# A two-network GNN kernel on one core: one GpSimd normalisation round per half for both norms, the GpSimd transfers in equal portions, and the convolution groups two halves later

## The chip, the cores and the metric

The kernel runs on one core of a Trainium2 chip. The metric is device time in microseconds (us); each kernel is run several times and the median is given. A profiled execution gives the rows of the trace: what each engine ran, for how long, and which wait ended last.

TensorE does matrix products and transpositions into PSUM, VectorE (DVE) and ScalarE (ACT) do elementwise work. GpSimd (POOL) does two things here: tiny arithmetic for the layer norms, and the indirect transfers (a gather or a scatter of 128 rows by an index column). SyncE (SP) issues the ordinary DMAs.

## The reference

There are 50,000 nodes with 128 features and 12,500 edges sorted by target. The first network is two graph convolutions with self loops, then a sigmoid, a residual and a layer norm. The second runs four gated (GRU) levels over the same graph, then a residual and a layer norm.

```python
h = gcn_conv(x, W1, b1, src, dst, n); h = gcn_conv(h, W2, b2, src, dst, n)
x = layernorm(x + sigmoid(h))
y = x
for l in range(4):
    m = y @ weight[l]
    agg = segment_sum(m[src], dst)
    y = gru_cell(agg, y, w_ih, w_hh, b_ih, b_hh)
out = layernorm(x + y + x)          # (y + node_embed) + residual, node_embed = x
```

Most nodes are no edge's target. For them both convolutions are one product and all four levels are dense, with agg = 0.

## The kernel before, in words

**Dense stage.** The nodes are cut into D = 49 batches of 1024 rows. A loop `for d in range(D + 2)` stands in each engine's program; one pass is called a half. In half d the engines do two of four levels of batch d (steps 0 and 2) and two of batch d-1 (steps 1 and 3), and prepare batch d+1. Each step is a reset gate, a candidate and an update gate: matrix products on TensorE, `reset`, `tanh`, `update` on ScalarE, and `gates_in`, `moved`, `gated`, `new_state` on VectorE. All engines run their instructions in the written order and meet through semaphores.

**The two norms of a batch.** VectorE takes statistics (`stats`) and combines them (`aggr`). GpSimd then makes the reciprocal deviation and the shift in four small instructions, called a round here (`rstd`: add epsilon, negate the mean, raise to the power -0.5, multiply). ScalarE applies them: `norm1(d+1)` in half d gives the input of batch d+1, from which the next half starts; `norm2` gives finished output rows, which SyncE stores (`store_out`). A batch has 8 blocks of 128 rows, so each round works on 128x8 elements. Before, every half has a round for norm 1 and a separate one for norm 2.

**The convolution's edges.** The 12,500 edges are 98 blocks of 128 (NT = 98), in NC = 13 groups of 8 blocks (the last has 2). Up to that point GpSimd issues 98 scatters of a record per edge (`rec_scatter`), then for each group 24 gathers: 8 of source rows (`first_rows`), 8 of target rows (`first_own`), 8 of records (`first_record`). These 392 transfers are called the first transfers here.

- `hop1(d)` names the group whose first hop is done in half d; before, groups 0 to 12 sit in halves 6 to 18, and GpSimd fetches each two halves earlier. In the half ahead of it, ScalarE scales the group's rows (`messages`, `own_rows`) and TensorE turns them (`first_turned`, signal `m_filled`).
- `hop2(d, part)` does the second hop, one group every two halves, from half H2 = 20. Its gathers (`second_rows`) read table tz.
- A group's buffer is one of two. So `first_rows(i)` waits for `m_filled` of group i-2, and `first_own(i)` for `xdd_ready` (the end of `own_rows`) of group i-2.

**Order on GpSimd before.** In a half with a group: 4 gathers, round for norm 1, 8 gathers, round for norm 2, 12 gathers. In half 19, the 8 gathers of the first second-hop group stand ahead of the round for norm 1.

**Edge stage.** After the 51 halves, four levels over 25 groups of the edges' targets follow. The change does not touch it, except for one wait on the output stores.

Of the kernel before, what the change touches and what calls it, by code (L numbers as in the profile page):

```python
# [5 lines left out]
def gcn_resnorm_ggnn_resnorm(  # L6
# [76 lines left out]
    H1 = 6  # L83
    H2 = H1 + NC + 1
    assert H2 + 2 * NC + 2 <= D

    def hop1(d):

        return d - H1 if 0 <= d - H1 < NC else None
# [7 lines left out]
    with ctx:  # L97
# [90 lines left out]
        vO = [sb(f"vO{i}", [P, JD, P]) for i in range(2)]  # L188
# [21 lines left out]
        class Norm:  # L210
            def __init__(self, tag):
                self.st = sb("st" + tag, [P, JD, 6])
                self.ag = sb("ag" + tag, [P, JD, 2])
                self.rs = sb("rs" + tag, [P, JD])
                self.nm = sb("nm" + tag, [P, JD])
                self.stats = sem("stats_ready_" + tag)
                self.aggr = sem("aggr_ready_" + tag)
                self.rstd = sem("rstd_ready_" + tag)
                self.nmr = sem("nmr_ready_" + tag)

        ln1, ln2, lnG = Norm("1"), Norm("2"), Norm("G")
# [64 lines left out]
        st_out = [sem("st_out0"), sem("st_out1")]  # L286
# [87 lines left out]
        def _(sp):  # L374
# [18 lines left out]
            def store_out(e):  # L393
                sp.wait_ge(o_ready, e + 1)
                if e == 1:
                    sp.wait_ge(st_out[0], 16)
                sp.dma_start(node_rows(out, e), vO[e % 2][:, :, :]).then_inc(st_out[e % 2], 16)
# [34 lines left out]
            for d in range(D + 2):  # L432
# [28 lines left out]
                if 0 <= d - 3:  # L461
                    store_out(d - 3)
# [12 lines left out]
                if d + 1 < D:  # L475
                    store_xn(d + 1)
                if 1 <= d <= D:
                    store_rows(d, 3)
# [20 lines left out]
            for a in range(2):  # L499
                sp.wait_ge(st_out[a], 16 * ((D + 1 - a) // 2))  # L500
# [3 lines left out]
        def _(pool):  # L504
# [6 lines left out]
            def rstd(ln, n, count, normed, before):  # L511

                pool.wait_ge(ln.aggr, n + 1)
                if before > 0:
                    pool.wait_ge(normed, before)
                nc.gpsimd.tensor_scalar(ln.rs[:, 0:count], ln.ag[:, 0:count, 1], EPS, None, ALU.add).then_inc(ln.rstd, 1)  # L516
                nc.gpsimd.tensor_scalar(ln.nm[:, 0:count], ln.ag[:, 0:count, 0], -1.0, None, ALU.mult)
                pool.wait_ge(ln.rstd, 2 * n + 1)
                nc.gpsimd.tensor_tensor(ln.rs[:, 0:count], ln.rs[:, 0:count], mhalf[:, 0:count], ALU.pow).then_inc(ln.rstd, 1)  # L519
                pool.wait_ge(ln.rstd, 2 * n + 2)  # L520
                nc.gpsimd.tensor_tensor(ln.nm[:, 0:count], ln.nm[:, 0:count], ln.rs[:, 0:count], ALU.mult).then_inc(ln.nmr, 1)  # L521
# [9 lines left out]
            def rec_scatter(batch):  # L531

                first, end = batch * BATCH, (batch + 1) * BATCH
                if batch >= 2:
                    pool.wait_ge(s_recsc[batch % 2], 16 * BATCH * (batch // 2))
                for t in range(first, end):
                    nc.gpsimd.indirect_dma_start(
                        out=rec[:, :], out_offset=bass.IndirectOffsetOnAxis(ap=scatI[:, t:t + 1], axis=0),
                        in_=recrow[:, t, :], in_offset=None, bounds_check=N - 1, oob_is_err=False).then_inc(s_recsc[batch % 2], 16)

            def first_rows(i, j0, j1):
                if j0 == 0:
                    pool.wait_ge(m_filled, max(i - 1, 0))
                gather(xsA[i % 2], x[:, :], srcI, i * JC + j0, max(min(j1, blocks_c(i)) - j0, 0), g_xs[i % 2], j0)

            def first_own(i, j0, j1):
                if j0 == 0:
                    pool.wait_ge(st_xd[i % 2], 16 * (i // 2))
                    pool.wait_ge(xdd_ready, max(i - 1, 0))
                gather(xdA[i % 2], x[:, :], dstI, i * JC + j0, max(min(j1, blocks_c(i)) - j0, 0), g_xd[i % 2], j0)  # L550

            def first_record(i):
                if i == 0:
                    for a in range(2):
                        pool.wait_ge(s_recsc[a], 16 * NT // 2)
                gather(recS, rec[:, :], srcI, i * JC, blocks_c(i), s_recg[i % 2], i * JC)
# [12 lines left out]
            rstd(ln1, 0, JD, xn_ready, 0)  # L569
# [3 lines left out]
            rec_scatter(0)  # L573
            for d in range(D + 2):
                i = hop1(d + 2)

                k = hop2(d + 3, 0)
                if d == 0:
                    rec_scatter(1)
                if i is not None:  # L580
                    first_rows(i, 0, 4)
                n = hop2(d + 1, 0)
                if n is not None:
                    second_rows(n, 7 if n else 0, JC)
                if d + 1 < D:
                    rstd(ln1, d + 1, JD, xn_ready, d + 1)
                if d < 4:
                    rec_scatter(3 * d + 2)
                    rec_scatter(3 * d + 3)
                if i is not None:  # L590
                    first_rows(i, 4, JC)
                    first_own(i, 0, 4)
                if k:
                    second_rows(k, 0, 2)
                n = hop2(d + 2, 0)
                if n:
                    second_rows(n, 4, 6)
                if d >= 2:
                    rstd(ln2, d - 2, JD, o_ready, d - 2)
                if d < 4:  # L600
                    rec_scatter(3 * d + 4)
                if i is not None:
                    first_own(i, 4, JC)
                    first_record(i)
# [4 lines left out]
                n = hop2(d, 1)  # L609
                if n is not None:  # L610
                    rstd(lnG, n, blocks_c(n), xn0_ready, n)

            def scatter(g):
                pool.wait_ge(oE_ready, g + 1)
                if g == 0:
                    for a in range(2):
                        pool.wait_ge(st_out[a], 16 * ((D + 1 - a) // 2))
# [328 lines left out]
        def _(act):  # L946
# [52 lines left out]
            def norm1(e, part):  # L999
                if part == 0:  # L1000
                    act.wait_ge(ln1.nmr, e + 1)
# [32 lines left out]
            def norm_g(i, part):  # L1034
                n = blocks_c(i)
                if part == 0:
                    act.wait_ge(lnG.nmr, i + 1)
# [19 lines left out]
            for d in range(D + 2):  # L1057
# [22 lines left out]
                if d >= 3:  # L1080
                    norm2(d - 3, 0)
                    norm2(d - 3, 1)
# [38 lines left out]
                if even:  # L1121
                    tanh(d, 2)

# [77 lines left out]
        def _(dve):  # L1201
# [41 lines left out]
            def aggr(ln, n, count):  # L1243
                dve.wait_ge(ln.stats, n + 1)
                if n:
                    dve.wait_ge(ln.nmr, n)
# [48 lines left out]
            def residual(e):  # L1295
# [3 lines left out]
                if e >= 2:  # L1299
                    dve.wait_ge(st_out[e % 2], 16 * (e // 2))  # L1300
                V.scalar_tensor_tensor(out=flat(vO[e % 2][:, :, :]), in0=flat(xf[:, :, :]), scalar=2.0, in1=MU[:, :],
# [145 lines left out]
            aggr(ln1, 0, JD)  # L1447
            edges_degrees()
            edges_columns()
            for d in range(D + 2):  # L1450
# [21 lines left out]
                if d + 1 < D:  # L1472
                    aggr(ln1, d + 1, JD)
# [13 lines left out]
                if d >= 2:  # L1487
                    dve.wait_ge(v_ready, d - 1)
                    stats(ln2, d - 2, vO[d % 2], 0, JD, JD)
# [16 lines left out]
                if d >= 2:  # L1506
                    aggr(ln2, d - 2, JD)
# [13 lines left out]
                if i is not None:  # L1521
                    aggr(lnG, i, blocks_c(i))
# [7 lines left out]
                if d == H1 + NC - 2:  # L1530
# [116 lines left out]
```

## Time and profile before

| what | value |
|---|---|
| median of 3 runs | 2537.37 us (2536.89 to 2538.13) |
| the profiled execution's own time | 2536.58 us |
| its span in the trace | 2534.8 us |
| PE busy | 2226.6 us (88%) |
| DVE busy | 1968.5 us (78%) |
| ACT busy | 1643.6 us (65%) |
| POOL busy | 1485.1 us (59%) |

The span runs from the first to the last instruction in the trace; the profiled execution's own time is 1.8 us longer. Shares are averages over stages that differ, so the slices of the page and windows between two rounds say more than the totals.

### The profile page before, as it was taken

What the parts mean: (1) busy time and instruction counts of PE and PEld (TensorE: products, weight loads), DVE (VectorE), ACT (ScalarE), POOL (GpSimd) and SP (SyncE); (2) the same over time, 40 slices, a digit from 0 to 9 for tenths busy, and PEclk for the clock granted to TensorE, in tenths of its full rate; (3) what the DMA queues carried; (4) which work ended last, traced back from release to release, by engine and by line L of the source; (5) the groups of instructions that cost most, each with busy time, mean ns of one, the idle gap of its engine ahead of it and who ended that gap; (6) DMA issues with size and microseconds to landing.
All of it is one profiled execution on the core that took longest, in us unless ns stands there. A gap on an engine that the chain in (4) does not pass through costs nothing.

```text
span 2534.8 us, 28250 instructions
## 1 busy us (share of the span) xinstructions
PE 2226.6 (88%) x8198; PEld 1209.1 (48%) x8198; DVE 1968.5 (78%) x3862; ACT 1643.6 (65%) x2495; POOL 1485.1 (59%) x1433
## 2 busy tenths in 40 slices
PE   5987888888899899999999999996897997989771
PEld 3443554545455455555555555553454554544330
DVE  3666686877789799999999999986575775768762
ACT  2666766767677688888888888885343443434542
POOL 3788888888861544444555442220773755737776
PEclk8999898989999999999999999998898998999985
DMA  4223454544443344444444444322231322323221
GB/s 118 92 84 121 130 162 127 168 129 138 148 141 130 128 147 153 160 153 154 159 164 155 151 157 142 137 102 92 81 95 54 91 81 70 95 71 80 70 75 45
DMA packets 213228, 301.10 MB, mean 119 GB/s; under 512 B 28644, under 2 KB 156378, under 8 KB 212818
## 3 DMA queue, kind: packets, MB, share of 16 engines
q1 hardware_dynamic: 181714, 248.91, 29.8%
q0 software_dynamic: 31360, 50.38, 7.7%
q8 instruction: 67, 1.10, 0.2%
q14 instruction: 87, 0.71, 0.1%
HBM read 120.10 MB, written 180.36 MB: 119 GB/s over the span
## 4 chain that ended last, share of the span: by engine, by line
PE 50%; POOL 6%; ACT 4%; issue 4%; DVE 4%; DMA 1%; POOLq 0%; DVEq 0%; ACTq 0%
PE pU L674 22%; PE pM L656 4%; PE pU L920 3%; POOL out_dram L620 3%; PE pU L921 3%; PE pU L928 3%; PE pU L936 3%; PE pU L935 3%; PE pM L933 3%; PE pM L668 2%; PE pM L650 2%; PE pG L650 2%; POOL xs L507 1%; PE pU L656 1%; POOL xd L507 1%
## 5 line engine op out<-in xcount | busy, mean ns | idle before, releaser
L674 PE MATMUL pU<-hT,whT 128*128 128x512 f32 x1764 | 855.6, 620 | 117.7 <-ACT zS L948 97.6
L674 PEld LDWEIGHTS pU<-hT,whT 128*128 128x128 f32 x1764 | 323.4, 197 | 461.3 <-issue 384.5
L948 ACT ACTIVATE rS<-pU,brz 128x1024 f32<-128x1024 f32 (+2 forms) x296 | 286.3, 967 | 278.9 <-PE pU L921 208.5
L516 POOL TENSOR_SCALAR rs<-ag 128x8 f32<-128x8 f32 x98 | 56.5, 577 | 570.9 <-DVE ag L1248 568.5
L1266 DVE SCALAR_TENSOR_TENSOR rS<-pU,b,rS 128x1024 f32<-128x1024 f32 x196 | 249.8, 1274 | 84.9 <-ACT rS L948 55.9
L948 ACT ACTIVATE zS<-pU,brz 128x1024 f32<-128x1024 f32 (+2 forms) x296 | 284.1, 960 | 41.8 <-PE pU L674 24.7
L1275 DVE TENSOR_TENSOR dS<-hT,rS 128x1024 f32<-128x1024 f32 x147 | 178.8, 1216 | 133.9 <-ACT rS L961 133.4
L507 POOL DMA_INDIRECT xd<-tx,idxX x196 | 197.6, 1008 | 130.1 <-issue 92.9
L674 PE MATMUL pU<-x1T,whT 128*128 128x512 f32 x588 | 270.9, 593 | 0.0
L961 ACT ACTIVATE rS<-rS,b 128x1024 f32<-128x1024 f32 x196 | 224.4, 1145 | 51.5 <-DVE rS L1266 50.9
L507 POOL DMA_INDIRECT xs<-tx,idxX x196 | 198.2, 1011 | 95.3 <-issue 58.2
L1282 DVE TENSOR_TENSOR dS<-dS,zS 128x1024 f32<-128x1024 f32 x196 | 238.5, 1217 | 14.4 <-DVE dS L1275 0.5
L1293 DVE TENSOR_TENSOR hT<-dS,rS 128x1024 f32<-128x1024 f32 x196 | 239.1, 1220 | 3.4
L656 PEld LDWEIGHTS pM<-ident,hT 128*128 128x128 f32 x1568 | 181.0, 141 | 99.8 <-issue 55.2
L1006 ACT ACTIVATE xn<-z,nm,rs 128x128 f32<-128x128 f32 x392 | 160.5, 483 | 91.2 <-POOL nm L521 91.2
L656 PE MATMUL pM<-ident,hT 128*128 128x128 f32 x1568 | 206.5, 275 | 7.6 <-DVE hT L1293 7.5
L1178 ACT ACTIVATE rS<-rS,b 128x512 f32<-128x512 f32 (+1 forms) x100 | 71.3, 713 | 188.8 <-DVE rS L1600 188.8
L1022 ACT ACTIVATE stg<-pM 128x1024 f32<-128x1024 f32 x147 | 149.1, 1014 | 66.9 <-PE pM L656 66.9
L1596 DVE SCALAR_TENSOR_TENSOR rS<-pU,b,rS 128x512 f32<-128x512 f32 (+1 forms) x100 | 73.9, 739 | 141.2 <-PE pU L928 138.5
L519 POOL TENSOR_TENSOR rs<-rs,mhalf 128x8 f32<-128x8 f32 x98 | 173.6, 1772 | 0.0
L1029 ACT ACTIVATE vO<-vO,nm,rs 128x128 f32<-128x128 f32 x392 | 156.0, 492 | 16.9 <-POOL nm L521 16.9
L674 PEld LDWEIGHTS pU<-x1T,whT 128*128 128x128 f32 x588 | 103.7, 191 | 90.0 <-issue 89.4
(189 smaller groups left out, 4103.0 us busy)
## 6 DMA issues: line engine op xcount, KB each, us to landing
tx<-stg SPq DMA_DIRECT2D x147, 512.0 KB, 2.8
xr<-in_x_dram SPq DMA_DIRECT2D x49, 512.0 KB, 3.7
tx<-xn SPq DMA_DIRECT2D x49, 512.0 KB, 2.7
xf<-tx SPq DMA_DIRECT2D x49, 512.0 KB, 4.4
out_dram<-vO SPq DMA_DIRECT2D x49, 512.0 KB, 5.3
tx<-stg SPq DMA_DIRECT2D x72, 256.0 KB, 2.3
xd_d<-hE SPq DMA_DIRECT2D x12, 512.0 KB, 4.6
tz<-zs SPq DMA_DIRECT2D x12, 512.0 KB, 3.3
```

The source lines that it names most:

```text
L507: nc.gpsimd.indirect_dma_start(out=buf[:, to + j, :], out_offset=None, in_=table, in_offset=bass.IndirectOffsetOnAxis(ap=ix[:, t + j:t + j ...
L519: nc.gpsimd.tensor_tensor(ln.rs[:, 0:count], ln.rs[:, 0:count], mhalf[:, 0:count], ALU.pow).then_inc(ln.rstd, 1)
L656: ins = nc.tensor.transpose(to[:, j * P:(j + 1) * P], cols[:, j * P:(j + 1) * P], ident[:, :])
L674: ins = nc.tensor.matmul(to[:, b * 512:(b + 1) * 512], whT[:, c * P:(c + 1) * P], h[:, b * 512:(b + 1) * 512], start=True, stop=True)
L948: return nc.scalar.activation(to, of, ACT.Sigmoid, bias=bias)
L961: nc.scalar.activation(rS[s % 2][:, :], rS[s % 2][:, :], ACT.Tanh, bias=b3[:, 0, 2:3]).then_inc(tanh_ready, 1)
L1006: ins = nc.scalar.activation(xn[:, j, :], z1[:, j, :], ACT.Identity, scale=ln1.rs[:, j:j + 1], bias=ln1.nm[:, j:j + 1])
L1029: ins = nc.scalar.activation(v[:, j, :], v[:, j, :], ACT.Identity, scale=ln2.rs[:, j:j + 1], bias=ln2.nm[:, j:j + 1])
L1266: V.scalar_tensor_tensor(out=rS[s % 2][:, :], in0=U[1 - s % 2][:, :], scalar=b3[:, 1, 2:3], in1=rS[s % 2][:, :], op0=ALU.add, op1=ALU.mult ...
L1275: V.tensor_tensor(dS[:, :], (x1T if k == 0 else hT[e % 2])[:, :], rS[s % 2][:, :], ALU.subtract).then_inc(diff_ready, 1)
L1282: V.tensor_tensor(dS[:, :], dS[:, :], zS[s % 2][:, :], ALU.mult).then_inc(gated_ready, 1)
L1293: V.tensor_tensor(hT[e % 2][:, :], dS[:, :], rS[s % 2][:, :], ALU.add).then_inc(h_ready, 1)
```

## The change

1. The rounds of both norms become one. `norms(d+1)` in half d treats norm 1 of batch d+1 and norm 2 of batch d-3 together, in tiles that hold both (agP, rsP, nmP: 16 columns, of which ln1 and ln2 are halves). Norm 2 is therefore applied a half later (`norm2(d-4)` in half d instead of `norm2(d-3)`), its tile vO has 3 buffers instead of 2, and the output store moves with it. VectorE's `aggr` of norm 2 in half d now waits for the round of the same half, since the round reads what it overwrites.
2. The 392 first transfers become one sequence, `transfers(first, end)`: 10 ahead of half 0, then 21 in every half, 5 of them ahead of the round and 16 behind it, through half 18.
3. The first-hop groups sit in halves 7 to 12 and 14 to 20 (`FIRST`), and H2 becomes 22. The second hop's gathers stand behind the round, the first group's too.

```diff
-    H1 = 6
-    H2 = H1 + NC + 1
-    assert H2 + 2 * NC + 2 <= D
+    FIRST = {7 + i + (i + 1) // 7: i for i in range(NC)}
+    H2 = max(FIRST) + 2
+    assert H2 + 2 * (NC - 1) + 4 <= D + 1
...
-        vO = [sb(f"vO{i}", [P, JD, P]) for i in range(2)]
+        vO = [sb(f"vO{i}", [P, JD, P]) for i in range(3)]
...
-                if 0 <= d - 3:
-                    store_out(d - 3)
+                e = d - 4 if d < D else d - 3
+                if e >= 0:
+                    store_out(e)
...
+            def rstd(ag, rs, nm, c0, c1, n, eps_ready, rstd_ready, nmr_ready):
+
+                nc.gpsimd.tensor_scalar(rs[:, c0:c1], ag[:, c0:c1, 1], EPS, None, ALU.add).then_inc(eps_ready, 1)
+                nc.gpsimd.tensor_scalar(nm[:, c0:c1], ag[:, c0:c1, 0], -1.0, None, ALU.mult)
+                pool.wait_ge(eps_ready, n + 1)
+                nc.gpsimd.tensor_tensor(rs[:, c0:c1], rs[:, c0:c1], mhalf[:, c0:c1], ALU.pow).then_inc(rstd_ready, 1)
+                pool.wait_ge(rstd_ready, n + 1)
+                nc.gpsimd.tensor_tensor(nm[:, c0:c1], nm[:, c0:c1], rs[:, c0:c1], ALU.mult).then_inc(nmr_ready, 1)
+
+            def norms(c):
+
+                if c < D:
+                    pool.wait_ge(ln1.aggr, c + 1)
+                if c >= 4:
+                    pool.wait_ge(ln2.aggr, c - 3)
+                if c:
+                    pool.wait_ge(xn_ready, min(c, D))
+                if c >= 5:
+                    pool.wait_ge(o_ready, c - 4)
+                rstd(agP, rsP, nmP, 0 if c < D else JD, 2 * JD if c >= 4 else JD, c, eps_P, rstd_P, nmr_P)
...
+            def transfers(first, end):
+
+                for n in range(first, min(end, 4 * NT)):
+                    if n < NT:
+                        rec_scatter(n)
+                        continue
+                    i, at = divmod(n - NT, 3 * JC)
+                    kind, j = divmod(at, blocks_c(i))
+                    if kind == 0:
+                        first_rows(i, j)
+                    elif kind == 1:
+                        first_own(i, j)
+                    else:
+                        first_record(i, j)
...
-            rec_scatter(0)
+            EACH, AHEAD, START = 21, 5, 10
+            transfers(0, START)
             for d in range(D + 2):
...
+                k, n, m = hop2(d + 3, 0), hop2(d + 2, 0), hop2(d + 1, 0)
+                at = START + d * EACH
+                transfers(at, at + AHEAD)
+                if m:
+                    second_rows(m, 7, JC)
+                if d < D:
+                    norms(d + 1)
+                transfers(at + AHEAD, at + EACH)
+                if m == 0:
+                    second_rows(m, 0, JC)
...
-                    act.wait_ge(ln2.nmr, e + 1)
-                v = vO[e % 2]
+                    act.wait_ge(nmr_P, e + 5)
+                v = vO[e % 3]
...
-                    aggr(ln2, d - 2, JD)
+                    aggr(ln2, d - 2, JD, nmr_P, d + 2)
```

Three places show how rows move. The first is GpSimd's order in a half with a first-hop group (hE holds the gathered rows, recS the records). Before:

```order
L507 DMA hE<-in_x_dram,srcI 128x128 [waits m_filled]
L507 DMA hE<-in_x_dram,srcI 128x128 x3
L516 TENSOR_SCALAR rs1<-ag1 128x8 [waits xn_ready,aggr_ready_1]
L517 TENSOR_SCALAR nm1<-ag1 128x8
L519 TENSOR_TENSOR rs1<-rs1,mhalf 128x8 [waits rstd_ready_1]
L521 TENSOR_TENSOR nm1<-nm1,rs1 128x8 [waits rstd_ready_1]
L507 DMA hE<-in_x_dram,srcI 128x128 x4
L507 DMA hE<-in_x_dram,dstI 128x128 [waits xdd_ready,st_xd1]
L507 DMA hE<-in_x_dram,dstI 128x128 x3
L516 TENSOR_SCALAR rs2<-ag2 128x8 [waits o_ready,aggr_ready_2]
...
L507 DMA hE<-in_x_dram,dstI 128x128 x4
L507 DMA recS<-rec,srcI 128x2 x8
```

Now, in half 13 (the round is the one for half 14, and the gather that waits for m_filled is the first of group 8):

```order
L515 DMA recS<-rec,srcI 128x2 x6
L521 TENSOR_SCALAR rsP<-agP 128x16 [waits xn_ready,o_ready,aggr_ready_2,aggr_ready_1]
L522 TENSOR_SCALAR nmP<-agP 128x16
L524 TENSOR_TENSOR rsP<-rsP,mhalf 128x16 [waits eps_ready_P]
L526 TENSOR_TENSOR nmP<-nmP,rsP 128x16 [waits rstd_ready_P]
L515 DMA recS<-rec,srcI 128x2 x2
L515 DMA hE<-in_x_dram,srcI 128x128 [waits m_filled]
L515 DMA hE<-in_x_dram,srcI 128x128 x7
L515 DMA hE<-in_x_dram,dstI 128x128 [waits xdd_ready,st_xd0]
```

The second round between the gathers is gone and the remaining one is twice as wide. A group's first gather no longer has a fixed place in the half: it stood at the half's start, and here it stands 2 transfers behind the round. It comes 5 transfers behind the round for groups 2 and 9. For groups 3 to 7 and 10 to 12 it comes 8 or more behind the round, or ahead of the next one, and groups 0 and 1 have no earlier group in their buffer.

The second place is GpSimd at the first gathers of the second hop (half 19 before; xs and mT hold the rows). Before:

```order
L507 DMA xs<-tz,idxZ 128x128 [waits zD_filled,st_zD,m2_filled,st_zs,s_idx]
L507 DMA xs<-tz,idxZ 128x128 x7
L516 TENSOR_SCALAR rs1<-ag1 128x8 [waits xn_ready,aggr_ready_1]
L517 TENSOR_SCALAR nm1<-ag1 128x8
L519 TENSOR_TENSOR rs1<-rs1,mhalf 128x8 [waits rstd_ready_1]
L521 TENSOR_TENSOR nm1<-nm1,rs1 128x8 [waits rstd_ready_1]
```

Now, in half 21:

```order
L521 TENSOR_SCALAR rsP<-agP 128x16 [waits xn_ready,o_ready,aggr_ready_2,aggr_ready_1]
L522 TENSOR_SCALAR nmP<-agP 128x16
L524 TENSOR_TENSOR rsP<-rsP,mhalf 128x16 [waits eps_ready_P]
L526 TENSOR_TENSOR nmP<-nmP,rsP 128x16 [waits rstd_ready_P]
L515 DMA xs<-tz,idxZ 128x128 [waits zD_filled,st_zD,m2_filled,st_zs,s_idx]
L515 DMA xs<-tz,idxZ 128x128 x7
```

The round, which ScalarE's `norm1` needs for the next half, moved ahead of these eight gathers and of their wait for the stored tables.

The third place is VectorE in a half with a group, at `aggr` of norm 2. Before:

```order
L1395 SCALAR_TENSOR_TENSOR zD<-pG,recrow,c_bc 128x128 x7
L1248 BN_AGGR ag<-st 128x2 [waits nmr_ready_2,stats_ready_2]
L1248 BN_AGGR ag<-st 128x2 x7
L1266 SCALAR_TENSOR_TENSOR rS<-pU,b,rS 128x1024 [waits n_filled,r_ready]
L1275 TENSOR_TENSOR dS<-hT,rS 128x1024 [waits h_ready,tanh_ready]
```

Now:

```order
L1424 SCALAR_TENSOR_TENSOR zD<-pG,recrow,c_bc 128x128 x7
L1277 BN_AGGR agP<-st 128x2 [waits nmr_ready_P,stats_ready_2]
L1277 BN_AGGR agP<-st 128x2 x7
L1295 SCALAR_TENSOR_TENSOR rS<-pU,b,rS 128x1024 [waits n_filled,r_ready]
L1304 TENSOR_TENSOR dS<-hT,rS 128x1024 [waits h_ready,tanh_ready]
```

The order stays; the wait is now for the common round of this half, where it was for the round of norm 2 of the half before.

## Rows read from the trace of the kernel before

**Rows 1.** The page: busy time by engine, and tenths in 40 slices of 63.4 us.

```profile
PE 2226.6 (88%) x8198; PEld 1209.1 (48%) x8198; DVE 1968.5 (78%) x3862; ACT 1643.6 (65%) x2495; POOL 1485.1 (59%) x1433
...
PE   5987888888899899999999999996897997989771
...
POOL 3788888888861544444555442220773755737776
```

**Rows 2.** Timeline of POOL, 579 to 626 us: start, duration, idle before in brackets.

```profile
585.59 1.88 POOL L507 DMA_INDIRECT recS<-rec,srcI  x1 [0.31 <-issue]
...
597.48 0.94 POOL L507 DMA_INDIRECT hE<-in_x_dram,srcI  x1 [0.30 <-issue]
598.50 0.77 POOL L516 TENSOR_SCALAR rs<-ag 128x8 f32<-128x8 f32 x1
...
600.56 2.73 POOL L519 TENSOR_TENSOR rs<-rs,mhalf 128x8 f32<-128x8 f32 x1
...
603.74 1.07 POOL L507 DMA_INDIRECT hE<-in_x_dram,srcI  x1 [0.16 <-issue]
...
614.39 0.26 POOL L516 TENSOR_SCALAR rs<-ag 128x8 f32<-128x8 f32 x1
...
617.06 1.07 POOL L507 DMA_INDIRECT hE<-in_x_dram,dstI  x1 [0.16 <-issue]
```

**Rows 3.** Windows between starts of norm 1's rounds: length, busy time, PE clock.

```profile
60.30:94.90 34.60, 29.56 (x93) 15.22 (x94) 19.45 (x31) 18.74 (x23) 27.73 (x26) 0.85 0.24 77
94.90:129.00 34.10, 30.91 (x109) 16.05 (x108) 23.80 (x42) 21.93 (x26) 27.29 (x25) 0.95 0.29 94
...
598.50:642.90 44.40, 38.18 (x158) 22.42 (x158) 33.53 (x63) 30.33 (x51) 36.91 (x33) 0.92 0.45 143
759.80:795.60 35.80, 34.50 (x143) 19.15 (x142) 33.82 (x70) 26.98 (x40) 5.60 (x9) 1.00 0.38 126
795.60:837.20 41.60, 38.20 (x143) 19.98 (x141) 37.83 (x78) 29.45 (x39) 15.50 (x17) 1.00 0.41 141
...
1202.90:1233.70 30.80, 30.29 (x120) 16.48 (x118) 30.52 (x76) 27.29 (x39) 16.90 (x17) 1.00 0.49 161
...
1661.70:1691.00 29.30, 29.17 (x109) 15.40 (x108) 25.73 (x51) 25.26 (x35) 5.58 (x8) 1.00 0.31 108
```

**Rows 4.** Timelines of ACT, PE and DVE beside the POOL rows, 594 to 623 us.

```profile
603.61 1.65 ACT L1006 ACTIVATE xn<-z,nm,rs 128x128 f32<-128x128 f32 x4 [6.34 <-POOL nm L521]
...
621.78 1.27 ACT L983 ACTIVATE hE<-hE,recrow 128x128 f32<-128x128 f32 x4
...
610.85 1.91 PE L650 MATMUL pG<-ident,hE 128*128 128x128 f32 x8
...
603.74 0.63 DVE L1248 BATCH_NORM_AGGREGATE ag<-st 128x2 f32<-128x6 f32 x8
...
610.94 1.23 DVE L1275 TENSOR_TENSOR dS<-hT,rS 128x1024 f32<-128x1024 f32 x1 [5.40 <-ACT rS L961]
```

**Rows 5.** The line of the power, L519: duration in ns, minimum, median, maximum.

```profile
L519 POOL TENSOR_TENSOR rs<-rs,mhalf x98: 1663/1676/2745, 36.6 to 1774.1; 128x8 f32<-128x8 f32 x98
L519 POOL TENSOR_TENSOR rsG<-rsG,mhalf x13: 712/2727/2728, 918.5 to 1652.2; 128x8 f32<-128x8 f32 x12, 128x2 f32<-128x2 f32 x1
```

**Rows 6.** Timeline of POOL: norm 1's rounds 1, 19 and 23, by their first instruction.

```profile
60.34 0.70 POOL L516 TENSOR_SCALAR rs<-ag 128x8 f32<-128x8 f32 x1
...
795.56 1.13 POOL L516 TENSOR_SCALAR rs<-ag 128x8 f32<-128x8 f32 x1 [18.39 <-DVE ag L1248]
...
926.49 1.12 POOL L516 TENSOR_SCALAR rs<-ag 128x8 f32<-128x8 f32 x1 [4.95 <-DVE ag L1248]
```

**Rows 7.** Timelines of POOL and ACT in a second-hop half, 1175 to 1185 us.

```profile
1175.41 0.26 POOL L521 TENSOR_TENSOR nm<-nm,rs 128x8 f32<-128x8 f32 x1
...
1183.76 0.25 POOL L516 TENSOR_SCALAR rs<-ag 128x8 f32<-128x8 f32 x1 [4.64 <-DVE ag L1248]
...
1178.69 1.64 ACT L1006 ACTIVATE xn<-z,nm,rs 128x128 f32<-128x128 f32 x4
```

More of the change, by code:

```diff
@@ L285, in gcn_resnorm_ggnn_resnorm @@
         o_ready = sem("o_ready")
-        st_out = [sem("st_out0"), sem("st_out1")]
+        st_out = [sem(f"st_out{i}") for i in range(3)]
         g_xs = [sem("g_xs0"), sem("g_xs1")]
@@ L497, in _ @@
                                      stE[q % 2][:, 0:blocks_e(g), :]).then_inc(st_edge[q % 2], 16)
-            for a in range(2):
-                sp.wait_ge(st_out[a], 16 * ((D + 1 - a) // 2))
+            for a in range(3):
+                sp.wait_ge(st_out[a], 16 * ((D + 2 - a) // 3))
             sp.wait_ge(s_scat, 16 * NT)
@@ L529, in _, with rec_scatter @@
                                     base=0, pattern=[[-1, P]], channel_multiplier=1).then_inc(s_const, 1)
-            def rec_scatter(batch):
-                first, end = batch * BATCH, (batch + 1) * BATCH
-                if batch >= 2:
+            def rec_scatter(t):
+                batch = t // BATCH
+                if t % BATCH == 0 and batch >= 2:
                     pool.wait_ge(s_recsc[batch % 2], 16 * BATCH * (batch // 2))
[L536 to L539, printed above, removed]
@@ L541, in first_rows @@
-            def first_rows(i, j0, j1):
-                if j0 == 0:
+                nc.gpsimd.indirect_dma_start(
+                    out=rec[:, :], out_offset=bass.IndirectOffsetOnAxis(ap=scatI[:, t:t + 1], axis=0),
+                    in_=recrow[:, t, :], in_offset=None, bounds_check=N - 1, oob_is_err=False).then_inc(s_recsc[batch % 2], 16)
+            def first_rows(i, j):
+                if j == 0:
                     pool.wait_ge(m_filled, max(i - 1, 0))
-                gather(xsA[i % 2], x[:, :], srcI, i * JC + j0, max(min(j1, blocks_c(i)) - j0, 0), g_xs[i % 2], j0)
@@ L615, in scatter @@
                 if g == 0:
-                    for a in range(2):
-                        pool.wait_ge(st_out[a], 16 * ((D + 1 - a) // 2))
+                    for a in range(3):
+                        pool.wait_ge(st_out[a], 16 * ((D + 2 - a) // 3))
                 for j in range(blocks_e(g)):
@@ L1122, in _ @@
                     tanh(d, 2)
+                if d == D - 1:
+                    norm2(D - 4, 0)
+                    norm2(D - 4, 1)
                 if d + 1 < D:
@@ L1241, in stats, with aggr @@
                     ins.then_inc(ln.stats, 1)
-            def aggr(ln, n, count):
+            def aggr(ln, n, count, normed, before):
                 dve.wait_ge(ln.stats, n + 1)
                 if n:
-                    dve.wait_ge(ln.nmr, n)
+                    dve.wait_ge(normed, before)
                 for j in range(count):
@@ L1446, in _ @@
             stats1(0)
-            aggr(ln1, 0, JD)
+            aggr(ln1, 0, JD, nmr_P, 0)
             edges_degrees()
@@ L1472, in _ @@
                 if d + 1 < D:
-                    aggr(ln1, d + 1, JD)
+                    aggr(ln1, d + 1, JD, nmr_P, d + 1)
                 if even:
```

108 lines of the change are left out of this document (43 added, 65 removed).

## The prediction

> **What bounds the kernel now.** The totals name no bound: TensorE is busy 88% of the span, GpSimd 59%. The slices do [rows 1]. From slice 3 to 11 GpSimd stands at 8 while TensorE stays at 7 or 8; then GpSimd falls to 6 and below and TensorE rises to 9. So the first 700 us have another limit than the rest, and they are where the change works.
>
> The timeline of GpSimd in this part shows no wait for another engine: a gather follows a gather with 0.30 us between [rows 2]. The timelines of the others show who waits for it: ScalarE sits idle 6.34 us before `norm1`, until GpSimd's round ends [rows 4]. Everything that starts the next half hangs on that round, so GpSimd's list of instructions sets the length of the half.
>
> My ruler is the start of norm 1's round, once per half; round c makes batch c's input. Windows between two rounds [rows 3] read as follows. With 24 gathers and two rounds in a half with a first-hop group: 44.4 us, of which GpSimd is busy 36.9 and nearly all the rest is the 0.30 between. With a group in its halves and no first transfer: 35.8 us, GpSimd 5.6. A late half without the edges: 29.3 us, with TensorE busy 29.2. So where GpSimd doesn't bind, a group's half takes 35.8 and a plain one 29.3.
>
> **What the change does, step by step.**
>
> *The wide round.* Only norm 1's and norm 2's rounds are merged. A round takes 5.24 us start to start where it meets busy VectorE (598.50 to 603.74) and 2.67 where it doesn't (614.39 to 617.06) [rows 2]. No row shows 16 columns. The power takes 1.676 us with 8 columns and 0.712 with 2 [rows 5], so 0.161 us a column, and I take 1.29 us more for 16. The bounds are nothing more (0) and twice (1.68).
>
> *The halves without a group.* Before, rounds 1 to 3 are 34.6 and 34.1 us apart [rows 3], with 21 scatters and one narrow round between. That is the new portion exactly. I take 34.35 up to round 4, and with the wide round 34.35 + 1.29 = 35.6 for rounds 4 to 7.
>
> *The halves with a group.* The window of 44.4 holds 24 gathers and rounds of 5.24 and 2.67, so a gather costs (44.4 - 7.91) / 24 = 1.52 us. Yet a gather alone takes 0.94 + 0.30 = 1.24, and others run to 1.88 [rows 2]; the excess comes where VectorE is busy. Two prices follow. Per gather: 21 x 1.52 + 5.24 + 1.29 = 38.5, or 35.9 with the round that meets nothing. Per half: clean work of 24 x 1.24 + 2 x 2.67 = 35.1 leaves 9.3 us of excess, and if the excess belongs to VectorE's work of a half, it stays: 21 x 1.24 + 2.67 + 1.29 + 9.3 = 39.3. I take 38.5, nearer the second. Either is above 35.8, so GpSimd would still set the pace, narrowly.
>
> The Trainium skill (SBUF — State Buffer, "Who interferes with whom") speaks for the second price: a VectorE instruction with two inputs in SBUF and a GpSimd instruction that reads SBUF exclude each other for a whole instruction. By it the excess would count VectorE's instructions, which the change does not reduce; the sum would be 11 x 0.8 = 9 us more.
>
> *New waits on GpSimd.* `first_rows(i)` needs group i-2 turned. Before, that transposition begins at 610.85 and takes 1.91 [rows 4], so it ends 9.0 us after the round's end at 603.74. Eight gathers behind the round took 10.65 us (603.74 to 614.39), 1.33 each. The new order puts group 8's first gather 2 transfers behind the round: a stall of 9.0 - 2.7 = 6.3. Groups 2 and 9 stand 5 behind: 9.0 - 6.7 = 2.3 each. The rest come after 8 or more (10.65 > 9.0): nothing. `first_own(i)` needs `own_rows(i-2)`, which ends at 623.05, 19.3 after the round; for groups 2, 8 and 9 it comes 8 gathers behind the point at 9.0, at 9.0 + 10.65 = 19.7: just nothing. What stands behind a stalled gather is the rest of the portion and then the next round, so each stall lengthens a half.
>
> *Second hop and tables.* Before, the window 795.6 to 837.2 takes 41.6 us [rows 3], since the round stands behind 8 gathers and their wait for the tables. Now the round goes first, and the gathers have the rest of half 21: gathers and wait are hidden as long as they take less than a half. If that cover were gone, the 41.6 would come back, about 11 us.
>
> *Edits costed at nothing.* The later `norm2` and store: ScalarE does the same 8 instructions at the same place, with an input that is ready a half earlier; the third vO buffer keeps the store as far from its reuse. VectorE's `aggr` of norm 2 waits for the half's own round, and behind it on VectorE stand `gates_in` and `moved` of step 2. Where GpSimd sets the pace, `aggr` already runs at 603.74, just as the round ends, and `moved` waits another 5.40 us for ScalarE, which itself waits for the round [rows 4]: covered. In a second-hop half the round ends at 1175.7, 1177.0 if wide, and `aggr` only lets GpSimd on at 1183.76 [rows 7]: 6 us of cover. `norm1` there starts at 1178.69, so the wide round fits too.
>
> **The sum**, by the ruler [rows 3, 6]. Round 1: one more scatter ahead of it, 60.3 + 1.4 = 61.7. To round 4: 3 x 34.35, 164.8. To round 7: 3 x 35.6, 271.6. To round 8: 38 (half of a group's extra, and 2.3 of stall; chosen), 309.6. To round 13: 5 x 38.5, 502.1. To round 14: 37 (a group behind it, none ahead; chosen), 539.1. To round 15: 37 + 6.3, 582.4. To round 16: 38.5 + 2.3, 623.2. To round 19: 3 x 38.5, 738.7, and here the transfers end; before, round 19 stood at 795.6. To round 20: 35.8, 774.5. To round 21: 32.5 (a group of 2 blocks, between 35.8 and 29.3), 807.0. To round 23: 2 x 30.8, 868.6. Before, round 23 stood at 926.5, so 57.9 us are gained there.
>
> Given back: the second hop ends two halves later, so two plain halves become second-hop halves, 2 x (30.8 - 29.3) = 3.0. The last group's pieces in halves 48 to 50 lie beside waiting engines. The edge stage stays. Net 55 us: 2536.6 - 55 = 2481.6 for a run like the profiled one, which is 0.8 below the median of the runs; I say **2482 us**.
>
> **The rivals.** A difference under 0.2% (5 us) is about what a measurement of this kernel can't tell from no change.
>
> *More gain.* The round falls where VectorE is quiet, or the power hardly grows; then GpSimd needs 35.9, as much as the other engines. For: half of the old rounds did meet nothing. Against: the transfers would then meet more. Eleven halves x 2.6 = 28 us: 2454.
>
> *Less gain.* The pace falls only to about 41.5: GpSimd holds 39.3, and a stall of 2.3 for the turned group comes in every half with a group, since ScalarE and TensorE run closer to it. For: 39.3 and 35.8 are near each other, and any delay on either side then adds. Against: in the new order most gathers that wait come after the transposition. Eleven x 3.0 = 33 us less: 2515.
>
> *Slower.* VectorE's new wait for the common round. If the round ended after VectorE reaches `aggr`, `gates_in` of step 2 would start late in every half, those after the transfers too, where TensorE has no slack. 27 halves from 22 on x 2.3 us would eat the 55 and 7 more: 2544. It decides from the point where the round ends 6 us later than 1177.0; it starts on the same `aggr` of norm 1 as before, so I see nothing to move it.
>
> *No effect.* GpSimd is not the pacemaker, and the halves keep 44.4 for another reason, TensorE's granted clock of 0.92 in the window, say: then about 2535. Against: in the window without transfers TensorE does the same work in 34.5 us at clock 1.00.
>
> **How the numbers follow.** Forecast 0.52, more gain 0.20, less gain 0.20, slower 0.05, no effect 0.03. Both gain rivals are in the range, with the power's bounds (15 rounds x -1.29 or +0.39) and the stalls (11 us more or none) taken in: **2450 to 2518**. The forecast's own bounds are 2465 to 2497. Faster 0.92, within 0.2% 0.03, slower 0.05.
>
> **What would show it.** In the new profile: GpSimd's slices at 8 or 9 up to slice 11 or 12, with TensorE's higher than before; one power per half near 2.97 us; windows between rounds near 35 up to round 7 and near 38.5 in halves with a group; idle time of GpSimd released by TensorE's transposition for groups 2, 8 and 9 alone; no window of 41.6 at the first second-hop group; round 23 near 869. Wrong would be: windows with a group over 41 (the less gain), GpSimd waiting for other engines in most of these halves, or VectorE idle before `aggr` of norm 2 with TensorE idle behind it in late halves (slower).

## The result and the profile after

The changed kernel takes 2474.67 us (median of 4 runs, 2473.77 to 2476.55) against 2537.75 us before, a ratio of 0.9752 (95% interval 0.9735 to 0.9769). It is 63 us faster; 2482 us was forecast.

The page of the changed kernel, parts 1 and 2, in slices of 61.9 us:

```profile
PE 2203.5 (89%) x8198; PEld 1196.1 (48%) x8198; DVE 1968.6 (80%) x3862; ACT 1644.9 (66%) x2495; POOL 1414.9 (57%) x1253
...
PE   4888999988999999999999999995997998979770
...
POOL 2788788877871444444444443213764737737776
```

Against [rows 1], TensorE stands at 9 in most slices from the fifth to the 27th, where it stood at 7 or 8 from the third to the eleventh; GpSimd's 180 fewer instructions take 70 us less. VectorE and ScalarE are busy for as long as before, in a shorter span.

Windows between starts of the merged round, in the columns of [rows 3] (length; busy us of PE, PEld, DVE, ACT, POOL; PE clock, DMA share, GB/s):

```profile
96.60:130.30 33.70, 28.28 (x96) 14.94 (x96) 22.24 (x40) 20.97 (x26) 26.84 (x26) 0.90 0.29 95
273.20:315.20 42.00, 36.29 (x142) 20.86 (x143) 27.75 (x45) 30.21 (x52) 32.63 (x25) 0.92 0.44 137
464.60:501.80 37.20, 35.30 (x157) 20.61 (x156) 33.60 (x63) 30.50 (x52) 30.69 (x26) 1.00 0.54 169
538.60:581.30 42.70, 36.88 (x157) 21.71 (x156) 28.97 (x53) 30.96 (x54) 29.82 (x26) 0.92 0.44 136
...
766.20:802.20 36.00, 34.67 (x143) 19.15 (x142) 33.79 (x70) 26.98 (x40) 5.48 (x5) 1.00 0.36 125
802.20:831.80 29.60, 28.16 (x107) 14.98 (x106) 27.52 (x56) 24.25 (x34) 4.52 (x5) 1.00 0.39 132
922.40:953.00 30.60, 30.56 (x125) 17.13 (x124) 28.75 (x53) 27.04 (x41) 9.48 (x8) 1.00 0.44 148
```

A half with a group takes 37.2 us in place of 44.4. Two windows stand out with 42.0 and 42.7, and the one behind the second takes 40.6: these three hold the stalls for turned groups. The window of 41.6 is gone; in its place the one from round 21 to 22 takes 29.6.

Timelines of GpSimd and ScalarE, the rows that answer to [rows 2, 4, 6]:

```profile
464.61 1.44 POOL L521 TENSOR_SCALAR rsP<-agP 128x16 f32<-128x16 f32 x1
466.13 0.26 POOL L522 TENSOR_SCALAR nmP<-agP 128x16 f32<-128x16 f32 x1
466.36 2.94 POOL L524 TENSOR_TENSOR rsP<-rsP,mhalf 128x16 f32<-128x16 f32 x1
469.38 0.68 POOL L526 TENSOR_TENSOR nmP<-nmP,rsP 128x16 f32<-128x16 f32 x1
470.22 2.03 POOL L515 DMA_INDIRECT hE<-in_x_dram,srcI  x1 [0.16 <-issue]
...
288.92 1.27 POOL L515 DMA_INDIRECT hE<-in_x_dram,srcI  x1 [3.21 <-PE pG L675]
...
552.78 1.54 POOL L515 DMA_INDIRECT hE<-in_x_dram,srcI  x1 [6.70 <-PE pG L675]
...
597.01 1.39 POOL L515 DMA_INDIRECT hE<-in_x_dram,srcI  x1 [3.10 <-PE pG L675]
...
861.03 1.14 POOL L521 TENSOR_SCALAR rsP<-agP 128x16 f32<-128x16 f32 x1 [7.28 <-DVE agP L1277]
...
470.09 1.65 ACT L1031 ACTIVATE xn<-z,nmP,rsP 128x128 f32<-128x128 f32 x4 [2.02 <-POOL nmP L526]
```

The power takes 2.94 us on 16 columns. GpSimd stalls for TensorE's transposition at groups 2, 8 and 9. ScalarE still waits for the round, 2.02 us where it waited 6.34: GpSimd still sets the pace here, by little. Round 23 starts at 861.0, which was 926.5.

VectorE's new wait, in the query on the line of `aggr`: what its engine sat idle for.

```profile
L1277 DVE BATCH_NORM_AGGREGATE agP<-st x784: 142/149/183, 36.0 to 1712.3; 128x2 f32<-128x6 f32 x196
...
  POOL nmP L526: 15.0, 6
```

VectorE waited for the common round six times, 15.0 us in all: in halves 3 to 6, 13 and 14 by the timeline. ScalarE waited for the same round there, each time longer (2.6 to 6.7 us). Behind half 14 VectorE never waited for it.

### The profile page after: what moved, and what is told of

Same layout as the page of the kernel before. It is cut to its first block, busy times and chain, and to the rows that moved or that the text cites. A ratio compares the mean times of both kernels' runs of the same rounds, so it can differ in the third digit from the quotient of the medians.

```text
span 2474.7 us, 28072 instructions
## 1 busy us (share of the span) xinstructions
PE 2203.5 (89%) x8198; PEld 1196.1 (48%) x8198; DVE 1968.6 (80%) x3862; ACT 1644.9 (66%) x2495; POOL 1414.9 (57%) x1253
## 4 chain that ended last, share of the span: by engine, by line
PE 47%; POOL 6%; DVE 5%; ACT 4%; issue 4%; DMA 1%; POOLq 0%; DVEq 0%; ACTq 0%
PE pU L699 20%; PE pM L681 4%; POOL out_dram L645 3%; PE pU L945 3%; PE pU L946 3%; PE pU L953 3%; PE pU L961 3%; PE pU L960 3%; PE pM L958 3%; PE pM L693 2%; PE pG L675 2%; PE pM L675 2%; PE pU L681 1%; POOL xd L515 1%; POOL xs L515 1%
## 5 line engine op out<-in xcount | busy, mean ns | idle before, releaser
L699 PE MATMUL pU<-hT,whT 128*128 128x512 f32 x1764 | 841.0, 611 | 79.7 <-ACT zS L973 56.7
L521 POOL TENSOR_SCALAR rsP<-agP 128x16 f32<-128x16 f32 (+1 forms) x53 | 49.9, 942 | 508.1 <-DVE agP L1277 487.9
L1295 DVE SCALAR_TENSOR_TENSOR rS<-pU,b,rS 128x1024 f32<-128x1024 f32 x196 | 249.7, 1274 | 59.7 <-ACT rS L973 37.2
L1031 ACT ACTIVATE xn<-z,nmP,rsP 128x128 f32<-128x128 f32 x392 | 160.7, 485 | 59.4 <-POOL nmP L526 59.4
L1054 ACT ACTIVATE vO<-vO,nmP,rsP 128x128 f32<-128x128 f32 x392 | 156.1, 492 | 6.0 <-POOL nmP L526 6.0
L524 POOL TENSOR_TENSOR rsP<-rsP,mhalf 128x16 f32<-128x16 f32 (+1 forms) x53 | 152.8, 2882 | 0.0
```

The source lines that it names most:

```text
L524: nc.gpsimd.tensor_tensor(rs[:, c0:c1], rs[:, c0:c1], mhalf[:, c0:c1], ALU.pow).then_inc(rstd_ready, 1)
L699: ins = nc.tensor.matmul(to[:, b * 512:(b + 1) * 512], whT[:, c * P:(c + 1) * P], h[:, b * 512:(b + 1) * 512], start=True, stop=True)
L1031: ins = nc.scalar.activation(xn[:, j, :], z1[:, j, :], ACT.Identity, scale=ln1.rs[:, j:j + 1], bias=ln1.nm[:, j:j + 1])
L1054: ins = nc.scalar.activation(v[:, j, :], v[:, j, :], ACT.Identity, scale=ln2.rs[:, j:j + 1], bias=ln2.nm[:, j:j + 1])
L1295: V.scalar_tensor_tensor(out=rS[s % 2][:, :], in0=U[1 - s % 2][:, :], scalar=b3[:, 1, 2:3], in1=rS[s % 2][:, :], op0=ALU.add, op1=ALU.mult ...
```

## The experiments

Times are medians. The kernel before took 2535 to 2537 us when measured beside them and 2537.75 in the result above, so a difference between two runs that were not measured together is good to some 2 us. The window figures not shown in a fence are differences of round starts in the run's timeline.

**e1_two_rounds**: the merged round taken apart again, two narrow rounds in a row.

```diff
-                rstd(agP, rsP, nmP, 0 if c < D else JD, 2 * JD if c >= 4 else JD, c, eps_P, rstd_P, nmr_P)
+                if c < D:
...
+                    rstd(agP, rsP, nmP, 0, JD, c, eps_P, rstd_P, nmr_P)
+                if c >= 4:
...
+                    rstd(agP, rsP, nmP, JD, 2 * JD, c - 4, eps_2, rstd_2, nmr_2)
```

> The changed kernel with two narrow rounds (128x8) one behind the other in place of the wide one; transfers, groups and second hop as changed. If GpSimd's list sets the length of halves 0 to 18, each half from 4 to 18 gains a round of 2.67 us or more and loses 1.27 us of the wide power: 15 halves x 1.4 to 2.5 us, so 21 to 38 us slower than the changed kernel, 2496 to 2512 us. If the other engines set these halves (35.2 us without transfers), merging was worth little: at most 5 us slower, under 2480 us.

Measured: 2487.42 us (ratio to before 0.981, 0.9794 to 0.9826), 12.7 above the changed kernel, between the two expectations. Its timeline shows why. The second narrow round takes 2.64 us start to start, and a window with a group 39.7 (2.5 more than merged). But the second round also fills the time in which group 8's first gather would stall:

```profile
431.30:471.00 39.70, 36.50 (x170) 21.87 (x169) 34.95 (x68) 30.36 (x52) 32.96 (x29) 1.00 0.50 155
...
476.16 0.24 POOL L522 TENSOR_SCALAR rsP<-agP 128x8 f32<-128x8 f32 x1
...
478.80 1.07 POOL L516 DMA_INDIRECT hE<-in_x_dram,srcI  x1 [0.16 <-issue]
...
560.40 1.39 POOL L516 DMA_INDIRECT hE<-in_x_dram,srcI  x1 [4.28 <-PE pG L677]
```

4.28 us (in another half than the round above) is its only such stall, where the changed kernel has 3.2 + 6.7 + 3.1 = 13.0. By this reading the merged round gives some 21 us and loses 9 of them again as stalls; e9 tests it.

**e2_round_first**: the kernel before, with the first second-hop group's gathers behind the round.

```diff
-                if n is not None:
-                    second_rows(n, 7 if n else 0, JC)
+                if n:
+                    second_rows(n, 7, JC)
                 if d + 1 < D:
                     rstd(ln1, d + 1, JD, xn_ready, d + 1)
+                if n == 0:
+                    second_rows(n, 0, JC)
```

> The kernel before, with only the first second-hop group's eight gathers put behind norm 1's round in half 19. If ScalarE's wait for that round made the window of 41.6 us, it falls to about 31 and the kernel takes about 2527 us, 10 us less than before. If the gathers only delay something else that takes their place, the second hop's start, it stays at 2537 us.

Measured: 2526.56 us, against 2535.61 for the kernel before beside it (0.9963, 0.9949 to 0.9977): 9 us, as expected. The window is 29.5 us where it was 41.6, and the next takes 29.7 where it was 28.0.

```profile
795.90:825.40 29.50, 28.07 (x106) 14.89 (x105) 27.45 (x56) 24.24 (x34) 5.53 (x8) 1.00 0.40 132
```

**e7_merged_24**: the merged round with the old pace.

```diff
-    FIRST = {7 + i + (i + 1) // 7: i for i in range(NC)}
+    FIRST = {6 + i: i for i in range(NC)}
...
-            EACH, AHEAD, START = 21, 5, 10
+            EACH, AHEAD, START = 24, 5, 10
```

> The changed kernel with portions of 24 and the groups in halves 6 to 18 as before (second hop from half 20): the merged round and the second hop's gathers behind it, without the even spread over more halves. If GpSimd's list sets the pace, a half with a group takes 24 x 1.51 + 5.45 = 41.7 us instead of 44.4, some 29 us in all, and 11 us come from the second hop's start: about 2497 us (2487 to 2507). If the even spread is what gives the gain: 2525 us or more. If merging alone gives it: 2480 us or less.

Measured: 2498.99 us (0.9856, 0.9839 to 0.9872), as the first theory had it: windows with a group take 41.4 us.

```profile
411.30:452.70 41.40, 36.92 (x158) 21.24 (x158) 33.50 (x64) 30.32 (x52) 33.99 (x29) 0.96 0.49 153
```

So of the 63 us, the merged round and the second hop's order make 37, about 9 of them the second hop's if it is worth here what it is in e2. The even portions and the later groups make 24, net of the 13.0 us of stalls that come with them: e7 has none. The 2 us left over lie between the two measurements of the kernel before.

**e3_ahead_1**: 1 transfer of each portion ahead of the round instead of 5.

```diff
-            EACH, AHEAD, START = 21, 5, 10
+            EACH, AHEAD, START = 21, 1, 10
```

> The changed kernel with 1 transfer of each portion ahead of the round instead of 5. If GpSimd's list sets the pace: every round comes 4 transfers earlier (5.8 us), and the stalls for the turned groups 2, 8 and 9 (3.2, 6.7 and 3.1 us in the changed kernel) shrink to about 1 us for group 8: 16 to 18 us faster, about 2458 us. If the stalls are covered by other work and the pace is set elsewhere: 2472 to 2477 us.

Measured: 2448.57 us (0.967, 0.9642 to 0.9698; one of the four runs took 2460.74), 26 us faster than the changed kernel and 9 more than expected. The stalls went as expected: one of 1.2 us is left. Round 1 came only 3.1 us earlier, since GpSimd then waits 3.38 us for VectorE's statistics. What the expectation lacked shows in two windows with a group, rounds 12 and 17 (columns as above):

```profile
451.00:487.40 36.40, 35.39 (x159) 20.60 (x158) 33.49 (x63) 30.34 (x51) 27.88 (x26) 1.00 0.56 174
...
633.90:671.10 37.20, 35.30 (x157) 20.62 (x156) 33.52 (x63) 30.52 (x52) 30.66 (x26) 1.00 0.51 158
```

and in GpSimd's first instruction of the round that ends each of them:

```profile
487.36 1.15 POOL L521 TENSOR_SCALAR rsP<-agP 128x16 f32<-128x16 f32 x1 [2.09 <-DVE agP L1277]
...
671.08 1.44 POOL L521 TENSOR_SCALAR rsP<-agP 128x16 f32<-128x16 f32 x1
```

The list is as long in both, 21 transfers and one wide round. In the first window GpSimd is done early and waits 2.09 us for VectorE; its list takes 36.4 - 2.1 = 34.3 us. In the second it never waits and takes 37.2. So a half with a group takes 36.4 when GpSimd's transfers hold nothing up, and GpSimd's list costs 2.9 us more when it runs late. All of that lies in the transfers: 22.3 us in the first window, with 3 of them over 1.1 us, and 25.3 in the second, with 7. What such a transfer meets is shown under e5. Over all 392 first transfers, the time beyond 0.94 us each is 95 us in the changed kernel and 72 here.

**e4_extra_gather**: one more gather in each of halves 1 to 18.

```diff
                 transfers(at + AHEAD, at + EACH)
+                if 1 <= d <= 18:
+                    pool.wait_ge(s_more, 16 * (d - 1))
+                    gather(spare, x[:, :], srcI, d, 1, s_more)
```

> The changed kernel with one more gather of 128 rows, into a spare buffer, behind the portion in each of halves 1 to 18. If GpSimd's list sets the pace in all of them: 18 x 1.5 = 27 us slower, about 2502 us. If other engines set the pace of the halves with a group (35.2 to 36 us without transfers) and GpSimd only follows: only the 7 halves without a group count, about 10 us, 2485 us.

Measured: 2492.56 us (0.9826, 0.981 to 0.9843), 17.9 us more than the changed kernel: 1.0 us for each gather, where a gather's mean price in the prediction was 1.52 and its clean one 1.24. Between rounds 2 and 7 and between rounds 8 and 14, where GpSimd never waits in either kernel, 11 extra gathers make the time 3.8 + 8.3 = 12.1 us longer, though they take 1.26 + 0.30 us each on average, 17.2 in all: other instructions of GpSimd got shorter, mostly in the first five of these windows. So GpSimd does set the pace, and over these eleven windows its excess over the clean durations did not grow with the number of gathers; the split is too uneven to say so of each window.

**e6_fewer_scatters**: 28 of the 98 record scatters left out (those edges' records are missing).

```diff
+                if t % BATCH >= 5:
+                    return
```

> The changed kernel with 5 of every 7 record scatters (it leaves the other 2 out, 28 of 98, so those edges' records are missing). If GpSimd's list sets the pace of the first halves, 6 transfers fewer a half take 8.8 us off until the other engines bind at 29 to 30 us: 4 to 5 halves x 4 to 6 us, 18 to 28 us faster, about 2452 us. If other engines set the pace there: within 5 us of 2475.

Measured: 2444.14 us (0.9644, 0.9628 to 0.9661), 30.5 us faster than the changed kernel, a little more than expected. The first windows fall to 29.3 us, what a late half without the edges took before, and GpSimd waits:

```profile
86.30:115.60 29.30, 28.64 (x103) 14.74 (x102) 23.73 (x35) 21.91 (x26) 19.66 (x20) 1.00 0.30 95
...
115.59 1.12 POOL L521 TENSOR_SCALAR rsP<-agP 128x8 f32<-128x8 f32 x1 [4.71 <-DVE agP L1279]
```

**e5_gate_one_column and e10_gate_one_input**: what stretches GpSimd's instructions. Both change `gated` in the dense stage and leave the gate out.

```diff
-                V.tensor_tensor(dS[:, :], dS[:, :], zS[s % 2][:, :], ALU.mult).then_inc(gated_ready, 1)
+                V.tensor_tensor(dS[:, 0:1], dS[:, 0:1], zS[s % 2][:, 0:1], ALU.mult).then_inc(gated_ready, 1)
...
+                V.tensor_scalar(dS[:, :], dS[:, :], 0.5, None, ALU.mult).then_inc(gated_ready, 1)
```

> The changed kernel with the gating product on 1 column instead of 1024 in the dense stage (it leaves out the gating of the other columns): 4 of about 14 VectorE instructions a half that read two inputs from SBUF become short. If these instructions are what stretches GpSimd's transfers from 0.94 to 1.2 us on average, GpSimd's transfers get shorter, by some 2 us a half: windows between rounds 1 to 4 of 33 us or less, windows with a group of 35.5 us, and the kernel is 25 to 40 us faster. If the stretching comes from elsewhere, the mean transfer stays at 1.16 to 1.21 us in these halves, and only late halves can get shorter, where TensorE is busy 96% and sets them: under 10 us.

> The changed kernel with the gating product of the dense stage replaced by a multiplication with 0.5, all 1024 columns, one input in SBUF (it leaves the gate out). If two inputs in SBUF are what holds GpSimd up, the transfers in halves with a group take 1.16 us as in the run with one column, or less, and these windows 36 us; if the length of VectorE's work holds it up, they stay near 1.21 and 37.1. Should the instruction run in a faster mode (0.6 us rather than 1.2), both the time and the kind change and only the mean transfer is read: above 1.21 would mean that this mode holds GpSimd up more.

Measured: 2423.75 us (0.9554) and 2441.82 us (0.9624), 51 and 33 us below the changed kernel. The first is more than the 25 to 40 expected. Up to round 23 some 33 us are gained, as the theory had it, but for only half of its reason: windows with a group take 36.0 us, not 35.5, with a mean transfer of 1.16 us where it was 1.21 (GpSimd's round waits for no engine there), so four of VectorE's instructions account for about 1 us of excess a half, not 2. In the traces another 20 us come behind round 23: 11 up to round 48, from halves that got shorter by 0.4 us each, and 9 in the last four windows between rounds.

```profile
446.50:482.50 36.00, 34.62 (x158) 20.55 (x157) 29.28 (x63) 30.16 (x52) 29.54 (x25) 1.00 0.55 173
```

In the second the instruction ran in 0.69 us instead of 1.22, so the test that was meant (one input, same length) did not take place. Its mean transfer (of the 21 in a window, as above) is 1.14 us, but the round takes 6.57 us from start to end where it took 5.45, and the windows are 36.9. VectorE's work does hold GpSimd up.

Which of VectorE's instructions do it can be read in the trace of the changed kernel, transfer by transfer:

```profile
470.22 2.03 POOL L515 DMA_INDIRECT hE<-in_x_dram,srcI  x1 [0.16 <-issue]
470.08 1.23 DVE L1311 TENSOR_TENSOR dS<-dS,zS 128x1024 f32<-128x1024 f32 x1
...
475.09 0.95 POOL L515 DMA_INDIRECT hE<-in_x_dram,srcI  x1 [0.30 <-issue]
475.10 1.25 DVE L1295 SCALAR_TENSOR_TENSOR rS<-pU,b,rS 128x1024 f32<-128x1024 f32 x1
...
311.02 4.16 POOL L515 DMA_INDIRECT hE<-in_x_dram,dstI  x1 [0.30 <-issue]
311.00 1.22 DVE L1322 TENSOR_TENSOR hT<-dS,rS 128x1024 f32<-128x1024 f32 x1
312.14 2.29 DVE L1397 TENSOR_TENSOR_SCAN agg<-contB,mT 128x1024 f32<-128x1024 bf16 x1
```

The gather beside an instruction that reads pU, in PSUM, takes 0.95 us; those beside instructions with both tensor inputs in SBUF take 2.03 and 4.16. This holds for the whole list. Of the 392 first transfers, 186 overlap an instruction with two SBUF inputs by more than 0.15 us; 110 of them take over 1.1 us, and they hold 90 of the 95 us beyond 0.94 each. Of the 164 that overlap none, one takes over 1.1 us. It is a count over one trace; of the runs, e5 alone cuts such instructions short and changes nothing else, and there the 95 us fall to 77. In e10, the 20 transfers that overlap its shorter instruction, and none with two SBUF inputs, take 1.05 us at most. The Trainium skill (SBUF — State Buffer, "Who interferes with whom") says that a VectorE instruction with two SBUF inputs contends with a GpSimd instruction that reads SBUF; these counts agree. The same section infers that descriptor generation is not hit by such an instruction, since it needs the write interface; here indirect transfers are held up, and no run shows what in them is.

**e9_two_rounds_ahead_1**: two narrow rounds as in e1, and 1 transfer ahead as in e3.

> The changed kernel with two narrow rounds and 1 transfer ahead of them. In e1 two rounds cost 12.7 us, and the stalls behind the round were 4.3 us in all instead of 13.0, since the second round fills the time. If the merged round's own worth is larger and was partly given back as these stalls, then without stalls on either side two rounds cost more: 18 to 30 us above e3_ahead_1 (2449), 2467 to 2479 us. If merging is worth 12.7 us whatever the stalls: about 2461 us.

Measured: 2486.25 us (0.9808, 0.9793 to 0.9823), 37.7 above e3, more than either expectation; the 21 us read in e1 fall short. No stall is left, and windows with a group stay near 39.7: two rounds keep GpSimd late in every half. From round 8 to 13, where none of these kernels stalls for a turned group, those with two rounds take 197.0 us here and in e1, against 181.5 in e3 and 186.5 in the changed kernel. So stalls are one part of the difference, and the windows that e3 brings down to 36.4 are another. Merging is worth some 38 us where the gathers behind the round do not stall, and 12.7 in the changed kernel.

**e8_portions**: e3 with other portions.

```diff
-            EACH, AHEAD, START = 21, 5, 10
-            transfers(0, START)
+            AHEAD, at = 1, 13
+            PORTION = [20] * 7 + [22] * 5 + [21, 18] + [21] * (D + 2 - 14)
+            transfers(0, at)
```

> The kernel with 1 transfer ahead of the round (e3_ahead_1), with other portions: 13 ahead of half 0, then 20 in halves 0 to 6, 22 in halves 7 to 11, 21 in half 12, 18 in half 13 and 21 again. In e3 GpSimd waits 2.1 us a half in the windows of rounds 9 to 13 and not at all in rounds 2 to 8 and 15 to 19. If each window is the larger of GpSimd's list and the other engines' work: seven transfers moved out of full windows and 3 put behind round 19 give 7 to 12 us, some of it lost where the windows of rounds 9 to 13 fill up: 2437 to 2444 us. If only the sum of the transfers counts: 2444 to 2449 us.

Measured: 2437.24 us (0.9609, 0.9596 to 0.9622), the fastest that computes the reference in full and within the first expectation: 37 us below the changed kernel, some 98 below before. Windows of rounds 12 and 17, with 22 and 21 transfers:

```profile
445.90:482.20 36.30, 35.29 (x158) 20.50 (x156) 33.39 (x63) 30.34 (x51) 29.55 (x26) 1.00 0.56 174
622.80:659.10 36.30, 35.28 (x158) 20.49 (x157) 33.32 (x63) 30.34 (x51) 27.83 (x25) 1.00 0.53 169
```

GpSimd is busy 1.7 us more in the first and the length is the same: here GpSimd no longer sets it, the other engines do. The portion of 18 in half 13 let it catch up, which e3 never did after its last stall. The window of round 17 also answers a doubt about e3: its 21 gathers are nearly those of e3's window of round 17, two places earlier in the sequence, and on time they keep GpSimd busy 27.8 us where e3's took 30.7. So it is the time at which they run, not their kind.

## Why the prediction was right, step by step

**The bound.** That GpSimd's list paced halves 0 to 18 holds, in the halves with a group by only 0.8 us (37.2 against 36.4). Adding to it costs time (e4), taking from it gains time until the other engines bind (e6 at 29.3 us, e8 at 36.3), and ScalarE's wait at `norm1` fell with it.

**The wide round.** 2.97 us was forecast for the power from a slope between 2 and 8 columns; it takes 2.94.

**Halves without a group.** 35.6 us each was forecast for rounds 4 to 7; they run from 166.7 to 273.2, 35.5 each.

**Halves with a group.** The term that was mis-sized most: 38.5 forecast, 37.2 measured. The prices of a gather agree: (37.2 - 5.6) / 21 = 1.50 against 1.52. The round is what differs. I carried over the 5.24 us of the round that met VectorE's work and added 1.29, which makes 6.5; the round takes 5.6 (464.61 to 470.22), since the power itself met nothing this time (2.94) where it had before (2.73 instead of 1.68). Over the eleven windows from round 8 to 19, 13 us less were used than forecast. Other terms missed the other way: 4 in group 2's window, 3.5 in that of the group of 2 blocks (36.0 against the 32.5 that I chose), 2 ahead of round 1. The two windows up to round 23 gave 2.7 more (29.6 and 29.3 against 30.8), and that from round 19 to 20 gave 0.6. So round 23 came 7.6 us earlier than forecast (861.0 against 868.6). That the whole came out so near is in part luck: misses of 9.5 and 17 us stand against each other. The price per half, 39.3, lay farther off; e4 shows that it is nearer the truth for one gather more or less, and e3 that the excess is no constant of a half either. What counts, by the rows under e5, is how many transfers meet a VectorE instruction with two SBUF inputs.

**The stalls.** Groups 2, 8 and 9 and no others stalled: 3.2, 6.7 and 3.1 us against 2.3, 6.3 and 2.3. Read from the order of the rows and a few times of the old trace, this was right in place and nearly in size. The windows around them ran longer than forecast at group 2 (42.0 against 38) and as forecast at groups 8 and 9 (42.7 against 43.3, 40.6 against 40.8). At group 2 the stall was 0.9 longer than forecast, and the gather of 4.16 us shown under e5 stands at this window's end.

**The second hop's start.** Its 41.6 us window became 29.6, and e2 gives 9 us for this alone.

**Edits costed at nothing.** The third buffer shows no wait, and `norm2` waits once for its round, 6.0 us in the last half, where it waited 6.2 before. VectorE's wait on the round shows 15.0 us in six places, all beside a longer wait of ScalarE for the same round. The slower rival had priced it for the late halves, where it is 0.

**Given back.** 3.0 us forecast, 5.4 found (65.5 gained at round 23, 60.1 over the span). About 2.6 went by round 48, the extra second-hop pair. Some 1.8 more went in the last halves, where pieces of the second hop now lie, and which I had called free: the edge stage's first gather starts at 1715.6 us where it started at 1776.6. There GpSimd's rounds 49 and 50 also wait for `norm2`, 18.7 us in all, which the kernel before does not show. What of this costs the 1.8 us, and what the last 0.9, no run tells.

**The rivals.** More gain (2454) would have needed 35.9 us windows; only one came near (36.1, from round 9 to 10), and e3 and e8 show that the other engines stop them at 36.4. Less gain did not come: the stalls kept to the three groups. Against "no effect" I compared a window with 143 TensorE instructions to one with 158, which is not the same work; the window of 37.2 settles it, with 157 of them in 35.3 us at clock 1.00.

## What to carry to other kernels

Where one engine's list paces a loop, read every wait in that list against the position that the new order gives it: the place of a gather behind the round, in transfers, told three stalls before the run, and moving four transfers past the round gained another 26 us. Once the pacing engine has slack in some passes and none in others, shift its work between them (20, 22 and 18 a pass instead of 21 gained 11 us more), and give it one light pass after a stall so that it can catch up. The worth of a shortened step depends on what waits behind it: the same merging was worth 13 us in front of stalls and 38 where the list could run on time.

## What the runs showed of the hardware that was not expected

The same number of transfers, 21, with one round on GpSimd take 34.3 us in one pass and 37.2 in another of the same kernel (e3), with VectorE as busy beside them (33.5 us): GpSimd's list is dearer when it runs late against VectorE. In e3 it stays late from round 14 on, in e8 a lighter pass ends it. Nearly all of the excess falls on transfers that overlap a VectorE instruction with two inputs in SBUF (90 of 95 us in the changed kernel), up to 4.16 us for a gather that takes 0.94 alone; VectorE instructions of the same length that read PSUM leave it at 1.09 or less. A gather added to a full list cost 1.0 us of time (e4), less than the 1.24 us of a gather that meets nothing.
